# Second product of a conditioned layer block: high and low weights streamed side by side into one PSUM bank

**Trace summary.** The page is one execution under the profiler, slowest core; times in us unless marked ns, Lnnn a source line. Parts: engine busy times, 40 slices in busy tenths (PEclk is TensorE's granted clock), DMA queues, the critical chain, the costliest instruction groups (busy, mean ns, idle before and its releaser), DMA issues.

```text
span 213.9 us, 3701 instructions
## 1 busy us (share of the span) xinstructions
PE 207.6 (97%) x1321; PEld 184.9 (86%) x1321; DVE 172.0 (80%) x370; ACT 132.8 (62%) x233; POOL 117.4 (55%) x96
## 2 busy tenths in 40 slices
PE   7999999899999999999999999999999999999994
PEld 3678889699989989998999999998999999999993
DVE  6699998699979796999978897878878787555755
ACT  4369659745749477694878476584947577444600
POOL 2456384958365626939594636646564655325320
PEclk9999999999999999999999999999999999999999
DMA  6998820000000000000000000020202010020205
GB/s 200 360 404 270 274 103 0 2 3 0 0 3 0 2 2 0 0 0 0 3 0 0 0 3 2 2 101 0 98 0 98 0 69 29 5 93 0 98 3 196
DMA packets 5201, 12.96 MB, mean 61 GB/s; under 512 B 706, under 2 KB 1090, under 8 KB 5188
## 3 DMA queue, kind: packets, MB, share of 16 engines
q1 hardware_dynamic: 5042, 12.72, 16.3%
q10 hardware_dynamic: 146, 0.07, 0.2%
HBM read 8.60 MB, written 4.19 MB: 60 GB/s over the span
## 4 chain that ended last, share of the span: by engine, by line
PE 90%; DVE 4%; POOL 3%; DMA 1%; ACT 1%; issue 0%; DVEq 0%
PE ps_o L795 40%; PE ps_h L777 40%; PE ps_n L760 6%; PE ps_o L740 2%; DMA brow<-ada_rows 1%; POOL norm L275 1%; PE ps_h L734 1%; POOL rstd L259 1%; PE ps_n L795 1%; PE ps_h L740 1%; POOL gated L269 1%; DVE n_lo L540 1%; DVE xhat L574 0%; DVE norm L584 0%; DVE norm L640 0%
## 5 line engine op out<-in xcount | busy, mean ns | idle before, releaser
L439 ACT ACTIVATE ps_h<-ps_h,cond 128x512 f32<-128x512 f32 x64 | 42.1, 657 | 59.9 <-PE ps_h L777 59.6
L795 PE MATMUL ps_o<-w_hi,g_hi 128*128 128x256 f32 x252 | 72.2, 286 | 0.0
L795 PE MATMUL ps_o<-w_hi,g_lo 128*128 128x256 f32 x252 | 71.3, 283 | 0.0
L795 PE MATMUL ps_o<-w_lo,g_hi 128*128 128x256 f32 x252 | 71.3, 283 | 0.0
L269 POOL TENSOR_TENSOR gated<-gated,gateb 128x512 f32<-128x512 f32 x30 | 40.7, 1357 | 46.2 <-DVE gated L552 46.0
L545 DVE TENSOR_TENSOR g_lo<-ps_h,g_hi 128x512 fp32r<-128x512 f32 x64 | 43.9, 687 | 23.7 <-ACT g_hi L442 23.4
L777 PE MATMUL ps_h<-n_hi,w_lo 128*128 128x512 f32 x128 | 50.7, 396 | 0.0
L777 PE MATMUL ps_h<-n_hi,w_hi 128*128 128x512 f32 x128 | 50.5, 394 | 0.0
L795 PEld LDWEIGHTS ps_o<-w_hi,g_hi 128*128 128x128 f32 x252 | 48.1, 191 | 1.9
L795 PEld LDWEIGHTS ps_o<-w_lo,g_hi 128*128 128x128 f32 x252 | 48.1, 191 | 1.8
L795 PEld LDWEIGHTS ps_o<-w_hi,g_lo 128*128 128x128 f32 x252 | 48.1, 191 | 0.0
(11 more groups left out here) (72 smaller groups left out, 187.7 us busy)
## 6 DMA issues: line engine op xcount, KB each, us to landing
X<-x SPq DMA_DIRECT2D x7, 512.0 KB, 4.4
y<-X SPq DMA_DIRECT2D x7, 512.0 KB, 2.6
w<-ssm_bwd_w SPq DMA_DIRECT2D x4, 256.0 KB, 5.5
w<-ff_w SPq DMA_DIRECT2D x4, 256.0 KB, 6.1
adaw<-ada_w SPq DMA_DIRECT2D x3, 256.0 KB, 4.6
X<-x SPq DMA_DIRECT2D x2, 256.0 KB, 3.2
adaw<-ffada_w SPq DMA_DIRECT2D x1, 512.0 KB, 5.7
b2s<-b SPq DMA_DIRECT2D x1, 384.0 KB, 8.1
```

The source lines that it names most:

```text
L439: nc.scalar.activation(ps_h[:, c, :], ps_h[:, c, :], func, bias=b1s[:, f * HC + c:f * HC + c + 1]).then_inc(s_gelu, 1)
L795: ins = nc.tensor.matmul(dst, g[:, c, t * P:(t + 1) * P], w[:, c, :], start=(c == 0 and n == 0), stop=(c == HC - 1 and n == 2))
```

**Old kernel.**

| what | value |
|---|---|
| time, median of 3 runs | 215.51 us (215.43 to 217.16) |
| profiled execution: its own time, its span | 215.71 us, 213.9 us |
| TensorE busy | 207.6 us, 97% of the span |
| VectorE busy | 172.0 us, 80% |
| ScalarE busy | 132.8 us, 62% |
| GpSimd busy | 117.4 us, 55% |
| second product (L795), each of three terms | 252 matmuls of 256 columns, 71.3 to 72.2 us |
| GpSimd bias add of half a block (L269, 128x512) | 1,357 ns mean |
| GpSimd shift of a block (L275, 128x1024) | 2,401 ns mean |
| VectorE gate of half a block (L552, 128x512) | 679 ns mean |
| chain that ended last, TensorE's share | 90% |

**Reference program.**

```python
m = mask[:, :, None]
shift, scale, gate_msa = jnp.split(silu(t) @ ada_w + ada_b, 3, axis=1)
norm = jnp.where(m, layernorm(x) * (1.0 + scale[:, None]) + shift[:, None], 0.0)
fwd = gelu(norm @ ssm_w1 + ssm_b1) @ ssm_w2 + ssm_b2
bwd = flip(gelu(flip(norm) @ bwd_w1 + bwd_b1) @ bwd_w2 + bwd_b2)
x = x + gate_msa[:, None] * jnp.where(m, fwd + bwd, 0.0)
shift_mlp, scale_mlp, gate_mlp = jnp.split(silu(t) @ ffada_w + ffada_b, 3, axis=1)
h = gelu_tanh((layernorm(x) * (1.0 + scale_mlp[:, None]) + shift_mlp[:, None]) @ ff_w1 + ff_b1)
out = x + gate_mlp[:, None] * (h @ ff_w2 + ff_b2)
```

**Change tried.** For blocks 2 to 13 the high and low parts of w2 lie side by side. The high part of g meets both in one matmul of 512 columns, into one PSUM bank; the low part of g is added into the first half of that bank. Tiles use the two banks in turn. ScalarE copies the second half of a bank into SBUF, VectorE adds the first half to it, both per tile. GpSimd multiplies the block by the gate and then adds the bias in two passes over 128x1024, where VectorE gated out of PSUM before. `gated` has two buffers, and the residual stands later in VectorE's step. The other blocks keep the second product they had.

```diff
 # GpSimd
-                add_bias(i - 2, fprev[0], 1)
+                if plain:
+                    add_bias(i - 2, q, fprev[0], 1)
+                else:
+                    times_gate(i - 2, q, fprev[0])
+                if not tail:
+                    reciprocal_std(i + 2, q)
+                    neg_mean_rstd(i + 2, q)
+                if not plain:
+                    add_gated_bias(i - 2, q, fprev[0])
                 if split:
...
-                if not tail:
-                    reciprocal_std(i + 2, q)
-                    neg_mean_rstd(i + 2, q)
-                add_bias(i - 1, fprev[1], 0)
                 if not tail:
                     add_shift(i + 2, fnext)
...
+            def times_gate(b, q, f):
+                upd = gated[q][:].rearrange("p (t d) -> p t d", d=D)
+                pool.wait_ge(s_gated, NT * b + NT)
+                nc.gpsimd.tensor_tensor(upd, upd, gate[f].unsqueeze(1).broadcast_to([P, NT, D]),
+                                        ALU.mult).then_inc(s_mult, 1)
+            def add_gated_bias(b, q, f):
+                upd = gated[q][:].rearrange("p (t d) -> p t d", d=D)
+                pool.wait_ge(s_mult, b - (WIDE0 - 1))
+                nc.gpsimd.tensor_tensor(upd, upd, gateb[f][:].unsqueeze(1).broadcast_to([P, NT, D]),
+                                        ALU.add).then_inc(s_upd, 2)
 # ScalarE
+            def low_part(b, t):
+                act.wait_ge(s_o, NT * b + (t + 1))
+                nc.scalar.activation(side[t % 2][:], wide_psum[t % 2][:, 1, :], ACT.Copy).then_inc(s_side, 1)
...
                 gelu(i, q, f, 0)
+                if not last:
+                    low_part(i - 1, 0)
                 gelu(i, q, f, 1)
                 if not last:
                     n_high(i + 1, 1 - q)
+                    low_part(i - 1, 1)
...
                 gelu(i, q, f, 2)
+                if not last:
+                    low_part(i - 1, 2)
                 gelu(i, q, f, 3)
+                if not last:
+                    low_part(i - 1, 3)
 # VectorE
+            def join(b, q, t):
+                if t == 0:
+                    dve.wait_ge(s_res, b - 1)
+                dve.wait_ge(s_side, NT * (b - WIDE0) + (t + 1))
+                nc.vector.tensor_tensor(gated[q][:, t * D:(t + 1) * D], wide_psum[t % 2][:, 0, :],
+                                        side[t % 2][:], ALU.add).then_inc(s_gated, 1)
...
                 g_low(i, q, 0)
                 if not tail:
                     variance(i + 2, q)
-                residual(i - 2, fprev[0])
+                join(i - 1, 1 - q, 0)
                 g_low(i, q, 1)
-                if not last:
-                    n_low(i + 1, 1 - q)
-                gate_half(i - 1, fprev[1], 0)
+                n_low(i + 1, 1 - q)
+                join(i - 1, 1 - q, 1)
+                residual(i - 2, q, fprev[0])
                 if not tail:
                     scale_rows(i + 2, fnext)
                 g_low(i, q, 2)
+                join(i - 1, 1 - q, 2)
                 g_low(i, q, 3)
-                gate_half(i - 1, fprev[1], 1)
+                join(i - 1, 1 - q, 3)
 # TensorE
+            def wide_product(b, q, f, t):
+                if t == 0:
+                    pe.wait_ge(s_ghi, HC * b + HC)
+                pe.wait_ge(s_gated, NT * b + (t - 1))
+                for c in range(HC):
+                    nc.tensor.matmul(wide_psum[t % 2], g_hi[q][:, c, t * P:(t + 1) * P], w2s[f][:, c, :, :],
+                                     start=(c == 0), stop=False)
+                if t == 0:
+                    pe.wait_ge(s_glo, HC * b + HC)
+                for c in range(HC):
+                    ins = nc.tensor.matmul(wide_psum[t % 2][:, 0, :], g_lo[q][:, c, t * P:(t + 1) * P],
+                                           w2_hi[f][:, c, :], start=False, stop=(c == HC - 1))
+                ins.then_inc(s_o, 1)
```

More of the change, by code:

```diff
@@ L37 @@
 EPS = 1e-6
+WIDE0 = 2
 HEAD = 2
@@ L67, in build @@
         g_lo = [sb(f"g_lo{q}", [P, HC, BT], F32R) for q in range(2)]
-        gated = sb("gated", [P, BW])
+        gated = [sb(f"gated{q}", [P, BW]) for q in range(2)]
+        side = [sb(f"side{j}", [P, D]) for j in range(2)]
         w1 = [sb(f"w1_{f}", [P, 2, KD, D]) for f in range(2)]
@@ L72, in build @@
         w2 = [sb(f"w2_{f}", [P, HC, D]) for f in range(2)]
-        w2_hi = [sb(f"w2_hi{f}", [P, HC, D], F32R) for f in range(2)]
-        w2_lo = [sb(f"w2_lo{f}", [P, HC, D], F32R) for f in range(2)]
+        w2s = [sb(f"w2_split{f}", [P, HC, 2, D], F32R) for f in range(2)]
+        w2_hi = [w2s[f][:, :, 0, :] for f in range(2)]
+        w2_lo = [w2s[f][:, :, 1, :] for f in range(2)]
         adaw = [sb(f"adaw{f}", [P, 3, KD, D]) for f in range(2)]
@@ L164, in build @@
         s_gated = sem("gated_ready")
+        s_side = sem("low_part_of_tile_copied")
+        s_mult = sem("update_times_gate_ready")
         s_upd = sem("update_ready")
@@ L180, in build @@
         last_psum = (ps_o[:, 0:2, :], ps_o[:, 2:3, :], ps_n[:, 0:1, 0:D])
+        wide_psum = (ps_o[:, 0:2, :], ps_o[:, 2:4, :])
         block = ctx.enter_context(nc.Block())
@@ L263, in neg_mean_rstd, with add_bias @@
                 nc.gpsimd.tensor_tensor(nmr[q][:], negm[q][:], rstd[q][:], ALU.mult).then_inc(s_nmr, 1)
-            def add_bias(b, f, j):
-                half = gated[:, 2 * j * D:(2 * j + 2) * D].rearrange("p (t d) -> p t d", d=D)
-                pool.wait_ge(s_gated, 2 * b + (j + 1))
+            def add_bias(b, q, f, j):
+                half = gated[q][:, 2 * j * D:(2 * j + 2) * D].rearrange("p (t d) -> p t d", d=D)
+                pool.wait_ge(s_gated, NT * b + (2 * j + 2))
                 nc.gpsimd.tensor_tensor(half, half, gateb[f][:].unsqueeze(1).broadcast_to([P, 2, D]),
                                         ALU.add).then_inc(s_upd, 1)
+            def times_gate(b, q, f):
[8 more added lines that the diff above has]
+                                        ALU.add).then_inc(s_upd, 2)
             def add_shift(b, f):
@@ L307, in _, with step @@
             split_lo(w2_lo[0], w2[0], w2_hi[0], 1, s_whi, 3)
-            def step(i, q, fprev, fnext, tail=False, split=None):
-                add_bias(i - 2, fprev[0], 1)
+            def step(i, q, fprev, fnext, plain=False, tail=False, split=None):
+                if plain:
[7 more added lines that the diff above has]
+                    add_gated_bias(i - 2, q, fprev[0])
                 if split:
@@ L341, in _ @@
             pool.wait_ge(s_gateb, 2)
-            add_bias(0, 0, 0)
+            add_bias(0, 0, 0, 0)
             reciprocal_std(4, 0)
             neg_mean_rstd(4, 0)
-            add_bias(0, 0, 1)
             add_shift(3, 0)
-            add_bias(1, 0, 0)
+            add_bias(0, 0, 0, 1)
+            add_bias(1, 1, 0, 0)
             add_shift(4, 0)
-            with pool.Fori(1, PAIRS - 1) as k:
-                step(2 * k + 1, 1, (0, 0), 0)
-                step(2 * k + 2, 0, (0, 0), 0)
+            step(3, 1, (0, 0), 0, plain=True)
+            step(4, 0, (0, 0), 0)
             step(NB - 3, 1, (0, 0), 0)
@@ L363, in _ @@
             step(ALL - 2, 0, (1, 1), 1, tail=True)
-            add_bias(ALL - 3, 1, 1)
+            times_gate(ALL - 3, 1, 1)
+            add_gated_bias(ALL - 3, 1, 1)
             last_x = X[:, (NB - 1) * BW:NB * BW].rearrange("p (t d) -> p t d", d=D)
@@ L369, in _ @@
                                     ALU.add).then_inc(s_pre, 1)
-            add_bias(ALL - 2, 1, 0)
-            add_bias(ALL - 2, 1, 1)
+            add_bias(ALL - 2, 0, 1, 0)
+            add_bias(ALL - 2, 0, 1, 1)
         @block.scalar
@@ L546, in g_low, with gate_half, residual @@
                                         ALU.subtract).then_inc(s_glo, 1)
-            def gate_half(b, f, j, first=False):
+            def gate_half(b, q, f, j, first=False):
                 if j == 0 and not first:
-                    dve.wait_ge(s_res, b)
-                dve.wait_ge(s_o, 2 * b + (j + 1))
+                    dve.wait_ge(s_res, b - 1)
+                dve.wait_ge(s_o, NT * b + (2 * j + 2))
                 nc.vector.tensor_tensor(
-                    gated[:, 2 * j * D:(2 * j + 2) * D].rearrange("p (t d) -> p t d", d=D),
+                    gated[q][:, 2 * j * D:(2 * j + 2) * D].rearrange("p (t d) -> p t d", d=D),
                     ps_o[:, 2 * j:2 * j + 2, :], gate[f].unsqueeze(1).broadcast_to([P, 2, D]),
-                    ALU.mult).then_inc(s_gated, 1)
-            def residual(b, f):
+                    ALU.mult).then_inc(s_gated, 2)
+            def join(b, q, t):
+                if t == 0:
+                    dve.wait_ge(s_res, b - 1)
+                dve.wait_ge(s_side, NT * (b - WIDE0) + (t + 1))
+                nc.vector.tensor_tensor(gated[q][:, t * D:(t + 1) * D], wide_psum[t % 2][:, 0, :],
+                                        side[t % 2][:], ALU.add).then_inc(s_gated, 1)
+            def residual(b, q, f):
                 tok = b - NB * f
@@ L563, in residual @@
```

(63 more changed lines are left out.)

**Forecast.** TensorE was taken to bound the kernel, saving 1.3 us, until a GpSimd-VectorE ring exceeded ten steps by 9 us; with lag and the saving taken off, about 6 us net, so 221.5 us. Predicted 221 us, range 215.5 to 227 us.

**After the run.** Run time stayed within half a per cent, up by 0.42%.

The changed kernel takes 216.17 us (median of 20 runs, 215.46 to 217.91) against 215.42 us before (median of 20 runs): a ratio of 1.0042, 95% interval 1.0025 to 1.0058. It is slower, by 0.4%. The prediction was 221 us, in a range of 215.5 to 227 us. The profiled execution has a span of 214.6 us, 0.7 us longer than before.

A forecast was written before the change was run, and what follows sets the result against it.

The forecast's parts named there:

- TensorE's gain: In the wide tiles of the second product: 1.40 us a tile, saving 0.03 us each, 1.3 us over 48 tiles.
- the price taken from the first product: In the kernel before, six matmuls of 512 columns took 1.39 us, so 0.232 us each was assumed for wide tiles.
- The ring: GpSimd and VectorE waiting for each other within a step: 12.7 us, up to 13.4, over the step of 12.1 us.
- ten steps: Steps 4 to 13, said to run the whole ring and exceed the step by 0.6, 1.2 or 0.8 us.
- scaling 1.95 us: VectorE's scaling behind the residual, entered in the ring at its duration in the kernel before, 1.95 us.
- power 1.18 and 1.93 us: GpSimd's power in the ring: 1.18 us, or 1.93 us in the second layer, both read in the kernel before.
- the excess of the ring over the step: Ring time beyond the 12.1 us step: 0.6, 1.2 and 0.8 us for two, four and four steps, 9 us.
- The 0.7 us for nmr and handoffs: In the ring, GpSimd's nmr with six handoffs between engines, estimated to add 0.7 us to 11.99 us.
- The way to the other side: The ring fits and TensorE keeps its 1.3 us: 214.2 us; chances 0.08 faster by over 1%, 0.20 within 1%.

**Why the prediction was wrong.**

A slowdown of about 5.5 us was forecast; 0.75 us came. The main cause of the measured 216.17 us (0.4% over the 215.42 us before): counted from the transposes of one step to those of the next, TensorE has eleven steps with wide tiles, from step 3 to step 14. It gains 0.2 us in each of nine of them, 1.84 us in all, and loses 1.98 us in the other two, steps 6 and 7, where GpSimd makes the low parts of the second layer's weights (four passes) beside VectorE's residual. The residual then takes 3.73 us in place of 1.67 us, inside a ring of waits between GpSimd and VectorE that the change has made tight. VectorE's join of a tile, which frees a PSUM bank, comes late behind that residual, and TensorE waits 1.9 us for two such joins. Without these four passes the changed kernel took 213.91 us and both steps took 11.96 us; the kernel before without them stayed at 215.45 us.

- **TensorE's gain: right in kind, too small.** The prediction put a tile with four matmuls of 512 and four of 256 columns at 1.40 us for 1.43 us, 1.3 us in all. The trace shows 1.38 us: four of 512 columns take 0.90 us, 0.225 us each, where the price taken from the first product was 0.232 us. A step of four tiles falls from 12.16 to 11.96 us, 2.2 us over eleven steps if nothing gets in the way.
- **The ring: found, and mis-sized.** The prediction named it (gate, power, bias add, residual, scaling, shift, gate) and put it at 12.7 us, up to 13.4 us with the second layer's power; it forecast TensorE to wait in ten steps. Where nothing else waits it measures 11.51 us: three passes of 2.40 us, power 1.02, residual 1.67, scaling 1.22, and 0.4 us for nmr and handoffs. That fits into 11.96 us, so TensorE waits for nothing in nine steps of eleven. The step that failed is the price of three terms of the ring's sum: scaling 1.95 us (measured 1.22), power 1.18 and 1.93 us (measured 1.02), nmr (the small GpSimd pass behind the power) and handoffs 0.7 us (measured 0.4). With them went the excess of the ring over the step in ten steps, which made up the whole forecast loss.
- **Why these terms were too long.** The 0.7 us for nmr and handoffs was an estimate. The scaling and the power were read in the kernel before, where the other engine was at work in the same moment. Its scaling of 1.95 us began at 68.49 us, 0.43 us after a bias add of GpSimd that ran to 69.36 us; its power of 1.93 us began at 149.21 us, under a residual of VectorE that ran to 150.26 us. The same trace had a scaling of 1.23 us, at 105.88 us; there it began ahead of GpSimd's bias add. GpSimd's and VectorE's lines before:

```profile
68.06 1.30 POOL L269 TENSOR_TENSOR gated<-gated,gateb 128x512 f32<-128x512 f32 x1 [2.43 <-DVE gated L552]
```

```profile
105.88 1.23 DVE L533 TENSOR_TENSOR norm<-xhat,rows 128x1024 f32<-128x1024 f32 x1
...
149.04 1.22 DVE L569 TENSOR_TENSOR X<-gated,X 128x1024 f32<-128x1024 f32 x1
```

- **What the new order changed in them.** In the ring these links wait for one another, so none of them runs beside another: in the changed kernel GpSimd sits idle, waiting for the scaling, while a scaling of 1.22 us runs from 69.53 us. The Trainium skill says in SBUF — State Buffer, section "SBUF: two separate sides", that a GpSimd operation that reads SBUF and a VectorE operation with two SBUF inputs take a shared port pair as an exclusive lock, so that the one that comes second waits out the whole instruction. The rows agree: from 150.26 us, the end of the residual, the delayed power needs another 0.88 us, and alone it takes 1.02 us in all.
- **The collision that did cost: missed.** The prediction didn't price the weight passes in the list of GpSimd. The change puts them behind the bias add, and so beside the residual that this add releases. In each of the two steps the ring takes about 13.56 us; in the first, slack hides 0.8 us of it (TensorE's step takes 12.76 us), in the second next to nothing is left to hide it (13.54 us). With the passes moved to VectorE, ahead of the residual, the steps took 12.0 and 12.6 us and the kernel 213.99 us, 0.9945 of before (0.9917 to 0.9973). How much of the slack ScalarE's copies of the weights' high parts had used up was not tried: with the low passes already out, leaving them out as well gave 213.77 us for 213.91 us.
- **The way to the other side was the nearer case.** The prediction had it that the ring might fit, and gave 214.2 us for that. The changed kernel without the weight passes took 213.91 us. That 216.17 us still lies near the low end of the range of 215.5 to 227 us is luck: the loss comes from the passes that it left out, and not from the ring in ten steps.
- **The edges, 0.56 us, are read from the traces and were not tried.** The transposes of step 3, where the eleven steps begin, come 0.32 us later than before, although those of step 2 come 1.14 us earlier (41.27 for 42.41 us). In between, the first wide tile of block 2 waits 0.7 us for both halves of block 1's gate: its threshold on `s_gated` is met only when both are counted, where the first narrow tile asked for one half only. From the transposes of step 14 to the end it takes 0.24 us longer, and its cause was left open.

**What to carry to other kernels.**

Before you add up a ring of two engines, look in the timeline at what the other engine did while each of the durations was taken. A duration with a collision in it belongs to the old order, and the new order brings collisions of its own: go through everything that stands in an engine's list between the links, also what runs in one or two steps only. Passes that cost nothing beside a residual with slack cost 2.3 us beside one inside the ring (216.17 for 213.91 us), and 2.2 us of it came back when the waiting engine did them itself, ahead of its residual (213.99 us).

**What was not expected of the hardware.**

- GpSimd's power over 128x4 takes 1.02 us in every step of the changed ring, and from 1.02 to 1.97 us in the kernel before, for the same form; nmr takes 0.20 us after and up to 0.29 us before.
- The residual's four passes (1.67 us alone) took 3.73 us beside two GpSimd passes of 2.73 us in all: 2.06 us longer, three quarters of the other's time. Of the four, the first two, each beside one of GpSimd's passes, took 1.5 us, and the last two 0.47 us.
- Six matmuls of 512 columns in the first product take 1.39 us (0.232 us each), four in the wide tile 0.90 us (0.225 us each), both at the full granted clock. Why the wide tile's are shorter was not tried.
